# Two-layer graph kernel: a rebuilt setup, one program block, eight checks on ScalarE, and every eighth expansion on GpSimd

### Which function is being tuned?

```python
# x (4096,128), adj (4096,4096) of zeros and ones; W, a, W1 small
Wh = x @ W;  s1 = Wh @ a[:128];  s2 = Wh @ a[128:]
e  = leaky_relu(s1[:, None] + s2[None, :], 0.2)
e  = where(adj > 0, e, -9e15)
x  = layernorm(x + elu(softmax(e, axis=1) @ Wh))          # first layer
d  = sum(adj, axis=1) ** -0.5
x  = layernorm(x + ((adj * d[:, None] * d[None, :]) @ x) @ W1.T)   # second layer
```

### What does the change do?

The setup loads x in eight pieces and the small inputs from ScalarE's queue, with eight matmuls on a constant ahead of the first transposes; the first row of scores is computed by one matmul rather than through transposed columns, and scaling of the features is cut differently. The general version's programs are appended to those of the first block, which waits for the flag; the flag is set ahead of the last two halves. Eight pieces (four of the first group, four of the last) that were loaded a second time are now tested by ScalarE during the first layer, which leaves 60. Two of 16 expansions per group go to GpSimd, with buffers of their own. The sums of odd groups in the second layer go to `he`, not to `h`.

```diff
-EXP_BUFS = 4
+ACT_BUFS = 3
+POOL_BUFS = 2
-SCALED = 8
-X_LOADS = 4
+SCALED = (0, 4, 8, 16, 24, 32)
+WARM = 8
...
         def act_early(u, c):
-            return () if isinstance(u, int) and u in (0, U - 1) else (2,)
+            if isinstance(u, int) and u == U - 1:
+                return (1, 3) if c >= CH // 2 else ()
+            return (2,)
...
-            return (30, 32, 34, 42, 50, 58, 64, 68)[w]
+            return (30, 33, 37, 44, 52, 60, 60, 60)[w]
...
+        def x1_sum(w):
+            return (h, he)[w % 2]
+        def by_pool(u, e):
+            return e in ((6, 13) if u < FIRST else (7, 15))
...
         def _(sp):
-            sp.dma_start(eye[:], ident).then_inc(eye_in, 16)
-            for q in range(X_LOADS):
...
+            for g in range(U):
+                sp.dma_start(x_sb[:, g * TILES:(g + 1) * TILES, :], x_v[g]).then_inc(x_in[g], 16)
             load(0, 0, wait=False)
...
-            sp.wait_ge(last_st, 32)
+            general.sync(sp)
...
         def _(pe):
+            pe.wait_ge(warm_set, 1)
+            for n in range(WARM):
+                pe.matmul(tb[:, 1, 0:P], blk[:, 0, 0:P], blk[:, 0, 0:P], start=True, stop=True)
             pe.wait_ge(eye_in, 16)
             turn_x(0)
...
+            turn_x(2)
             pe.wait_ge(wa_sb, 1)
             features(0)
-            for q in range(2, X_LOADS):
-                turn_x(q)
-                features(q - 1)
-            features(X_LOADS - 1)
+            for g in range(3, U):
+                turn_x(g)
+                features(g - 2)
+            features(U - 2)
...
+            pe.matmul(tb[:, 3, :], w0[:, F:F + 1].to_broadcast([P, P]), xT[:, 0:TILES, :].rearrange("p a n -> p (a n)"),
+                      start=True, stop=True).then_inc(s1_ready, 1)
+            features(U - 1)
...
-            for a in range(TILES):
-                last = pe.matmul(tb[:, 3, a * P:(a + 1) * P], r_col[:, a:a + 1].to_broadcast([P, P]), eye[:],
-                                 start=(a == 0), stop=True, skip_group_check=True)
-            last.then_inc(r0_ready, 1)
-            pe.transpose(tb[0:JB, 2, 0:P], r_col, eye[:]).then_inc(rT_ready, 1)
-            for q in range(AHEAD):
+            for q in range(1, AHEAD):
                 transposes(0, q)
+            pe.wait_ge(exps, 3)
+            pe.transpose(tb[0:JB, 2, 0:P], r_col, eye[:]).then_inc(rT_ready, 1)
...
             convolve(U - 1, 0, late_turn, half=1)
-            project(U - 1, (U - 1) % 2, half=0)
-            convolve(U - 1, late_turn, JB, half=1)
             pe.wait_ge(bad_ready, 2)
             pe.matmul(tb[0:1, 2, 0:1], badc[:, 0:1], ones_col[:], start=True, stop=False)
             pe.matmul(tb[0:1, 2, 0:1], badc[:, 1:2], ones_col[:], start=False, stop=True).then_inc(bad_sum, 1)
+            project(U - 1, (U - 1) % 2, half=0)
+            convolve(U - 1, late_turn, JB, half=1)
             project(U - 1, (U - 1) % 2, half=1)
+            general.tensor(pe)
...
         def _(act):
+            act.dma_start(eye[:], ident).then_inc(eye_in, 16)
+            act.dma_start(w0[:, 0:F], w_gat).then_inc(w0_in, 16)
+            act.dma_start(a_rows, a_gat.rearrange("(k p) o -> k (p o)", p=P)).then_inc(a_in, 16)
+            act.dma_start(w1, w_gcn).then_inc(w1_in, 16)
...
-            act.activation(r_col, s_col[:, 0, :], ACT.Exp, scale=-(1.0 - SLOPE)).then_inc(exps, 1)
...
-            act.wait_ge(r0_ready, 1)
-            act.copy(r_row[:, 0, :], tb[:, 3, :]).then_inc(r0_sb, 1)
+            act.wait_ge(s1_prep, 1)
+            act.activation(r_row[:, 0, :], r_row[:, 0, :], ACT.Exp, scale=-(1.0 - SLOPE)).then_inc(r0_sb, 1)
...
+            if by_pool(u, e):
+                return
...
         def _(pool):
+            def expand(u, e):
+                freed_by = used_by(item(u, e))
+                pool.wait_ge(kept, (u + 1) * QUADS)
+                if freed_by is not None:
+                    pool.wait_ge(wide_used, freed_by + 1)
+                bits, to = bytes_of(u, e)
+                pool.tensor_copy(to, bits).then_inc(wide_pool, 1)
...
+            after_out = [[(4, 7)], [(4, 15)], [(5, 7)], [(5, 15), (6, 7)], [(6, 15), (7, 7)], [(7, 15)], []]
+            expand(FIRST, 7)
+            expand(FIRST, 15)
             for w in range(U - 1):
                 layer1_out(w, w % 2)
+                for u, e in after_out[w]:
+                    expand(u, e)
...
         def _(dve):
+            dve.memset(blk[:, 0, 0:P], 1.0).then_inc(warm_set, 1)
...
+            dve.wait_ge(s1_ready, 1)
+            dve.tensor_scalar(r_row[:, 0, :], tb[:, 3, :], smax[:, 2:3], 0.0, ALU.add, ALU.max).then_inc(s1_prep, 1)
...
                 elif half != 1:
-                    dve.wait_ge(o_ready, w)
+                    dve.wait_ge(o_ready, w - 1)
...
+            dve.wait_ge(bad_sum, 1)
+            dve.tensor_scalar(flag[:], tb[0:1, 2, 0:1], 0.0, None, ALU.is_gt).then_inc(flag_set, 1)
             for half in range(2):
                 layer1_res(U - 1, 1, half)
-                moments(U - 1 + U + half, half_tiles[half])
+                moments(U - 1 + U + half, half_tiles[half], x1_sum(U - 1))
                 last_out(half)
-            dve.wait_ge(bad_sum, 1)
-            dve.tensor_scalar(flag[:], tb[0:1, 2, 0:1], 0.0, None, ALU.is_gt).then_inc(flag_set, 1)
+            general.vector(dve)
```

More of the change, by code:

```diff
@@ L1 @@
 from contextlib import ExitStack
+from dataclasses import dataclass
+from typing import Callable
 import numpy as np
@@ L1108, in build_general @@
-def build_general(nc, x, adj, w_gat, a_gat, w_gcn, ident, out, flag):
+@dataclass
+class General:
+    sync: Callable
+    tensor: Callable
+    scalar: Callable
+    gpsimd: Callable
+    vector: Callable
+def build_general(nc, sems, x, adj, w_gat, a_gat, w_gcn, ident, out, flag, flag_set, last_st):
     N, F = x.shape
@@ L1129, in sem @@
         def sem(name):
-            return ctx.enter_context(nc.semaphore("g_" + name))
+            return sems.enter_context(nc.semaphore("g_" + name))
         rows = sb("rows", [P, N])
@@ L1167, in build_general @@
         acc = ps("acc", [P, 2, SUPER])
+        idle = sem("idle")
         w_in = sem("w_in")
@@ L1214, in one, with needed, all_idle, sync @@
             return v[:, bass.ds(t, 1), :].rearrange("p o f -> p (o f)")
-        block = ctx.enter_context(nc.Block())
-        def where_needed(eng):
-            needed = eng.value_load(flag[0:1, 0:1], min_val=0, max_val=1)
-            return eng.If(needed != 0)
-        @block.sync
-        def _(sp):
-            with where_needed(sp):
+        def needed(eng):
+            eng.wait_ge(flag_set, 1)
+            return eng.value_load(flag[0:1, 0:1], min_val=0, max_val=1) != 0
+        def all_idle(eng):
+            eng.drain().then_inc(idle, 1)
+            eng.wait_ge(idle, 5)
+        def sync(sp):
+            flagged = needed(sp)
+            sp.wait_ge(last_st, 32)
+            with sp.If(flagged):
+                all_idle(sp)
                 sp.dma_start(eye[:], ident).then_inc(w_in, 16)
@@ L1251, in _, with tensor @@
                 sp.wait_ge(out_st, 16 * T)
-        @block.tensor
-        def _(pe):
-            with where_needed(pe):
+        def tensor(pe):
+            with pe.If(needed(pe)):
+                all_idle(pe)
                 pe.wait_ge(w_in, 64)
@@ L1317, in _, with scalar @@
                     convolve(t)
-        @block.scalar
-        def _(act):
-            with where_needed(act):
+        def scalar(act):
+            with act.If(needed(act)):
+                all_idle(act)
                 def copy_groups(n):
@@ L1350, in _, with gpsimd @@
                     turn_sums(t)
-        @block.gpsimd
-        def _(pool):
-            with where_needed(pool):
+        def gpsimd(pool):
+            with pool.If(needed(pool)):
+                all_idle(pool)
                 pool.wait_ge(const_set, 2)
@@ L1363, in _, with vector @@
                     pool.tensor_tensor(rstd[:], vpe[:], mhalf[:], ALU.pow).then_inc(rstd_ready, 1)
-        @block.vector
-        def _(dve):
-            with where_needed(dve):
+        def vector(dve):
+            with dve.If(needed(dve)):
+                all_idle(dve)
                 dve.memset(mhalf[:], -0.5).then_inc(const_set, 1)
@@ L1460, in build @@
         flag = ctx.enter_context(nc.sbuf_tensor("flag", [1, 1], I32))
-        build_common(nc, x, adj, w_gat, a_gat, w_gcn, ident, out, flag)
-        build_general(nc, x, adj, w_gat, a_gat, w_gcn, ident, out, flag)
+        flag_set = ctx.enter_context(nc.semaphore("flag_set"))
+        last_st = ctx.enter_context(nc.semaphore("last_st"))
+        general = build_general(nc, ctx, x, adj, w_gat, a_gat, w_gcn, ident, out, flag, flag_set, last_st)
+        build_common(nc, x, adj, w_gat, a_gat, w_gcn, ident, out, flag, flag_set, last_st, general)
 _INS = ["x", "adj", "L0_gnn_W", "L0_gnn_a", "L1_gnn_W"]
```

1779 lines of the change are left out of this document (936 added, 843 removed).

### What did one profiled run look like?

One profiled execution on the slowest core, in us unless ns is written; L12 is line 12 of the kernel. 1 busy time (PEld: TensorE's weight loads), 2 busy tenths in 40 slices (PEclk: granted clock), 3 DMA queues, 4 the chain that ended last, 5 costly groups with the idle time before them and its releaser, 6 DMA issues.

```text
span 437.6 us, 8637 instructions
## 1 busy us (share of the span) xinstructions
PE 407.3 (93%) x3060; PEld 380.1 (87%) x3060; DVE 361.9 (83%) x724; ACT 368.2 (84%) x635; POOL 110.2 (25%) x115
## 2 busy tenths in 40 slices
PE   4959999999999999999999999997999999999960
PEld 3949999999999999999999999994677688888960
DVE  1378889999999999999999999836778677999982
ACT  2389688999999999999999796469999999999930
POOL 0051002023022022022022023032300057446660
PEclk9988999999999999999999999999999999999995
DMA  7859987879979979979879985049999957999930
GB/s 248 345 195 347 359 286 218 298 240 356 322 254 353 312 249 357 307 241 360 308 232 349 312 266 217 1 117 396 399 402 365 397 175 206 348 318 367 371 129 28
DMA packets 36488, 124.19 MB, mean 284 GB/s; under 512 B 4353, under 2 KB 5025, under 8 KB 36193
## 3 DMA queue, kind: packets, MB, share of 16 engines
q1 hardware_dynamic: 33904, 115.03, 74.9%
q0 software_dynamic: 2496, 8.65, 5.1%
q10 hardware_dynamic: 48, 0.02, 0.0%
HBM read 115.28 MB, written 8.40 MB: 283 GB/s over the span
## 4 chain that ended last, share of the span: by engine, by line
PE 59%; DVE 15%; ACT 13%; issue 5%; POOL 4%; DMA 2%; SPq 0%; DVEq 0%; POOLq 0%; ACTq 0%
PE acc L505 48%; ACT wide L728 11%; DVE marks L856 8%; PE tb L437 6%; PE acc L450 2%; DVE blk L948 2%; DVE h L1076 2%; POOL blk L828 2%; DVE stats L1004 2%; PE acc L543 1%; POOL rstd L775 1%; DMA feat<-in_adj 1%; DMA adjT<-in_x 1%; PE tb L427 1%; DVE mv L1013 1%
## 5 line engine op out<-in xcount | busy, mean ns | idle before, releaser
L505 PE MATMUL acc<-feat,blk 128*128 128x129 f32 x2048 | 241.8, 276 | 2.8 <-DVE blk L948 2.8
L505 PEld LDWEIGHTS acc<-feat,blk 128*128 128x128 f32 x2048 | 235.7, 193 | 3.9 <-DVE blk L948 3.2
L948 DVE SCALAR_TENSOR_TENSOR blk<-r_row,q_col,tb 128x512 f32<-128x512 f32 x256 | 181.9, 741 | 19.7 <-PE acc L505 11.3
L543 PE MATMUL acc<-wide,y_sb 128*128 128x512 f32 (+1 forms) x576 | 122.2, 371 | 4.1 <-ACT wide L728 4.1
L728 ACT CAST wide<-adjT 128x1024 fp32r<-128x1024 uint8 x128 | 122.6, 1047 | 0.4 <-PE acc L543 0.4
L543 PEld LDWEIGHTS acc<-wide,y_sb 128*128 128x128 f32 x576 | 95.6, 189 | 28.2 <-ACT wide L728 12.4
L611 ACT ACTIVATE adj<-chunk 128x1024 uint8<-128x1024 f32 x104 | 108.6, 1046 | 0.4 <-ACT adjT L651 0.4
L658 ACT COPY adjT<-tb 128x512 int32<-128x512 int32 x64 | 36.3, 577 | 33.7 <-DVE blk L948 33.5
L856 DVE SCALAR_TENSOR_TENSOR marks<-feat 128x1024 uint8<-128x1024 f32 x42 | 52.1, 1242 | 7.0 <-DMA feat<-in_adj 3.1
L856 DVE SCALAR_TENSOR_TENSOR marks<-chunk 128x1024 uint8<-128x1024 f32 x36 | 50.8, 1411 | 0.0
L437 PE MATMUL tb<-eye,adj 128*128 128x128 f32 x256 | 38.9, 277 | 0.0
(11 more groups left out here) (89 smaller groups left out, 214.6 us busy)
## 6 DMA issues: line engine op xcount, KB each, us to landing
chunk<-in_adj SPq DMA_DIRECT2D x128, 512.0 KB, 5.3
feat<-in_adj SPq DMA_DIRECT2D x42, 512.0 KB, 5.7
adj<-in_adj SPq DMA_DIRECT2D x26, 512.0 KB, 5.6
y_scratch<-yp POOLq DMA_DIRECT2D x8, 512.0 KB, 7.6
adjT<-in_x SPq DMA_DIRECT2D x4, 512.0 KB, 5.6
x<-in_x SPq DMA_DIRECT2D x8, 256.0 KB, 6.4
x_scratch<-x POOLq DMA_DIRECT2D x8, 256.0 KB, 2.9
y_sb<-y_scratch SPq DMA_DIRECT2D x1, 2048.0 KB, 8.7
```

The source lines that it names most:

```text
L505: last = pe.matmul(sums[:, a // 2, a % 2, :], blk[:, k % RING, a * P:(a + 1) * P], feat[:, k, 0:F + 1], start=(k == 0 and a % 2 == 0), sto ...
L543: last = pe.matmul(acc[:, bank, rows], y_sb[:, t, part, :], wide_at(n, half)[:, t % group, :], start=(t == 0 and part == 0), stop=(t == JB ...
L948: dve.scalar_tensor_tensor(blk[:, k % RING, :], r_row[:, par, :], q_col[:, k:k + 1], tb_byte[:, k // QUAD % BANKS, :, k % QUAD], ALU.max, ...
```

### What were the times without the change?

| | |
|---|---|
| time, median of 3 runs | 438.44 us (437.83 to 440.37) |
| the profiled execution: own time, span | 439.47 us, 437.6 us |
| busy: PE, ACT, DVE, POOL | 407.3, 368.2, 361.9, 110.2 us |
| 0 to 25 us: PE, ACT, DVE busy | 17.00, 9.74, 8.72 us |
| first attention matmul (L505) starts | 29.71 us |
| 70 to 270 us (first layer): PE, ACT, DVE busy | 199.94, 184.57, 188.13 of 200 us |
| 320 to 400 us (second layer): PE, ACT, DVE busy | 79.47, 79.58, 64.87 of 80 us |
| last two stores issued from | 427.71 us |

### What happened to the run time?

Faster: a run takes 3.1% less time than it did.

The changed kernel took 424.9 us (median; 424.66 to 426.7) against 439.05 us of the kernel before, a ratio of 0.9686 (95% interval 0.9645 to 0.9727): 14 us faster.

What follows compares the result with a forecast made beforehand. The prediction took ScalarE's expansions to pace the second layer, with TensorE the next limit, and setup and end to add their own time: 438.4 - 6 (setup) - 7 (second layer) - 6 (end) = 419.4 us; predicted 419.5, range 411 to 429.

Steps and rivals of the forecast that it cites:

- the 7 us of the second layer: Second layer: ScalarE sets the pace; moving 16 of 128 expansions takes 15 us off it, of which half, 7 us, is kept.
- the setup: Before the first attention matmul, which started at 29.71 us: three savings of about 2 us each, counted as 6 us.
- the first layer: First layer: TensorE is full and ScalarE's eight more counts fit its slack, so no change in time.
- the end: After the second layer's last sums: early flag, fewer checks ahead and no second block shrink 15.2 us by about 6.
- the three parts of 2 us: Setup: early start at the higher clock; finer x loads with interleaved copies; score row without transposed column; about 2 us each.
- the one for TensorE's clock: Setup: feature matmuls, 16 in 3.84 us at first, start early at the higher clock, saving about 2 us.
- the 15 us of moved expansions: Second layer: ScalarE's time freed by moving 16 of 128 expansions, at 0.96 us each, to GpSimd.
- The strongest way to a slower kernel: Second layer: GpSimd's expansions, 7 us each, keep TensorE waiting; it grows by 25 us, total about 451; chance of slower 0.04.
- I had put it at 2.6: Second layer: GpSimd's price per expansion, from its 128x1032 operation of 2.57 us; 16 take about 41 us, which it can spare.

### Why the kernel became faster, and why by less than was forecast

The kernel became 14 us faster by three shortenings at its two ends, and by next to nothing in the 390 us between. The first attention matmul starts 6.0 us earlier (29.71 to 23.70 us). The last arithmetic follows the last matmul of the second layer after 4.5 us instead of 8.4. And the program ends 4.1 us behind the last arithmetic instead of 6.9; that is in the profiled execution, whose last store was late, and in two variants with the same end (one with all expansions on ScalarE, one without the eight matmuls on a constant) it was 2.2 us. The first layer took 261.3 us in both kernels, the second 131.3 and 131.1.

The forecast was 419.5 us, 19 us less, as 6 + 7 + 6. The time came out inside its range of 411 to 429 although the 7 us of the second layer did not come at all: the setup was right in sum, the first layer stayed as it was, as forecast, and the end gave more than its 6 us.

The setup was forecast at 6 us and was 6.0 (5.5 in two variants of the changed kernel with the same setup). Of the three parts of 2 us, the one for TensorE's clock is shown: without the eight matmuls on a constant the feature matmuls began at 240 ns each again, the granted clock's first entry at the full level came at 11.77 instead of 4.55 us, and the first attention matmul came 1.8 to 2.3 us later. From the end of the last feature matmul to the first attention matmul it took 5.4 us instead of 6.8, 1.5 us for the score row made without a transposed column and the transposes pulled forward, which were not tried apart. The rest, about 2.5 us by difference, is left for finer loads, interleaving and the other cut of the scaling; it was not measured by itself.

The second layer was forecast to fall by 7 us and fell by 0.2: this is the step that failed. The forecast said that ScalarE sets the pace, as it was never idle, that TensorE's 0.236 us for a matmul hid waiting of unknown size, and that half of the 15 us of moved expansions could therefore be kept. It hid almost none: with ScalarE's expansions cut in half in the kernel before, TensorE did 192 matmuls in a row in 43.82 us, 0.228 us each. Four of them, one expansion's worth, are 0.91 us, and ScalarE needed 0.95: two engines within 4% of each other, both full. From the fifth group of 64 matmuls on, eight projection matmuls (1.05 us together) come to every 16 expansions, and there ScalarE no longer held TensorE up at all: the groups took 15.42 us whether ScalarE did all of its casting or half. Halving it shortened the second layer by 5.7 us, all in the first four groups, and 3.1 of that in the first, where ScalarE still ends the first layer. The Trainium skill's page "TensorE: Matmul & The Clock Gate", section "Back-to-back issue gap", gives for an isolated matmul of 512 columns N/2.4 + 2.5, 216 ns, and 131 ns for a sustained stream; this trace agrees with neither, at 227 ns from start to start, and the measurement decides.

Of these 5.7 us the move to GpSimd got 2.5 in the first four groups (68.3 to 65.8 us) and gave 2.3 back in the later ones. One of its expansions came late, since it is queued behind the normalisation of a group, which VectorE's checks stretch (four of its operations took 4.75 us beside checks, 1.74 us after the last one):

```profile
375.95 4.19 POOL L1301 TENSOR_SCALAR blk<-he,shift,rstd 128x128 f32<-128x128 f32 x3
...
381.08 1.05 POOL L1262 CAST wide_yp<-adjT 128x1024 fp32r<-128x1024 uint8 x1
381.32 1.90 DVE L1336 SCALAR_TENSOR_TENSOR marks<-feat 128x1024 uint8<-128x1024 f32 x1
382.07 2.06 POOL L1262 CAST wide<-adjT 128x1024 fp32r<-128x1024 uint8 x1
...
382.18 1.20 PE L976 MATMUL acc<-wide_yp,y_sb 128*128 128x512 f32 x4 [0.82 <-POOL wide_yp L1262]
...
403.86 1.74 POOL L1301 TENSOR_SCALAR blk<-he,shift,rstd 128x128 f32<-128x128 f32 x4 [0.20 <-POOL rstd L1222]
```

In this timeline of the changed kernel TensorE starts on `wide_yp` just when GpSimd has made it, having waited 0.8 us; that group took 16.8 us instead of 15.4. That is 1.4 of the 2.3 us; the others are spread over the rest of the later groups, and no run shows their cause. With all expansions back on ScalarE the second layer took 131.7 us and the kernel 425.7: the move of 16 expansions is worth about half a microsecond, which the times alone do not show.

The end was forecast at 6 us and gave 6.6 in the profiled execution, 8.5 by the ends of the two variants named above. Two causes are shown, each by itself. With 8 of 68 late checks left out of the kernel before, more evenly spread, the last arithmetic followed the last matmul after 4.4 us instead of 8.4, and the time fell from 438.8 to 435.1 us: what held the end was VectorE's queue of checks (3.9 us), with GpSimd's normalisation, slowed beside them, 0.4 us behind it. Their number and their spread were not tried apart, nor was the second tile for odd groups. With the general version put back in a second block the changed kernel took 430.75 us, with 7.2 us behind the last arithmetic against 2.2 us in the two variants with one block: entering that block cost 5 us, and setting the flag early does not by itself save it.

The strongest way to a slower kernel, GpSimd at 7 us for an expansion, did not come about: an expansion took 1.05 us, and at most 2.06 when it started during a check.

### What carries over to other kernels?

A busy engine without idle time is not yet the one limit: before moving work off it, take the pace of its partner from stretches where that one is not made to wait, and price the move by the difference of the two paces (here 0.95 against 0.91 us), not by the work moved. Look at the ends first when the middle is full on two engines: a queue of side work ahead of the last sums (4 us), a second block (5 us) and a setup on a slow clock (2 us) each cost more than the 15 us of moved casts gave back (0.5 us). Work given to an engine that also serves the end of each group might better be queued ahead of that service than behind it; this was not tried here.

### What did the runs show of the hardware that was not expected?

- GpSimd's expansion of 128x1024 bytes took 1.05 us, about what ScalarE needs (1.047 us each, started every 0.95); I had put it at 2.6.
- A check on VectorE and an expansion on GpSimd that fall together behave as if the later one waited for the earlier. In the timeline above the expansion of 381.08 us took its 1.05 us; the check that started during it took 1.90 us instead of 1.23 and ended 1.1 us after it; the expansion that started during that check took 2.06 us and ended 0.9 us after it. Of the changed kernel's 16 expansions, the five that started well inside a check took 1.24 to 2.06 us, the other eleven 1.03 to 1.05. The Trainium skill's page "GPSIMD Engine Reference", section "Key points", says that GpSimd shares its SBUF interfaces with VectorE, with contention from VectorE's instructions that have two SBUF inputs; the check reads its piece as both of its inputs, and the trace agrees.
- The warmed TensorE did not keep its clock through the wait before the first attention matmul. Windows of the changed kernel (us, then busy PE, PEld, DVE, ACT, POOL, the granted clock, DMA share, GB/s):

```profile
20.00:25.00 5.00, 2.85 (x15) 2.15 (x14) 4.36 (x12) 2.72 (x8) 2.66 (x2) 0.66 0.35 138
25.00:30.00 5.00, 5.00 (x31) 4.85 (x31) 5.00 (x7) 5.00 (x11) 5.00 (x3) 0.66 0.83 259
30.00:35.00 5.00, 4.34 (x40) 4.15 (x37) 4.82 (x9) 5.00 (x10) 1.38 (x1) 1.00 1.02 368
```

TensorE was busy 2.85 of 5 us there. The clock fell to its lower level, 1.2 GHz, from 21.61 to 28.44 us by the trace's entries (0.50 over that window), and the first 32 attention matmuls took 6.20 us, where the next 32 took 3.74 from 30.61 us on. So part of the setup's cost still lies in the first layer, in both kernels: the kernel before was on the lower level from 26.77 to 30.19 and again from 33.60 to 37.01 us. Its variant with 60 checks did not fall a second time, and its first layer took 258.3 us instead of 261.3.
